# Graph attention with experts: three PSUM banks in a ring for the maxima's score pieces, one bank for all contexts

**Profiler page.** The page is one execution under the profiler, slowest core; times in us unless marked ns, Lnnn a source line. Parts: engine busy times, 40 slices in busy tenths (PEclk is TensorE's granted clock), DMA queues, the critical chain, the costliest instruction groups (busy, mean ns, idle before and its releaser), DMA issues. The chain is left out here.

```text
span 1022.0 us, 20745 instructions
## 1 busy us (share of the span) xinstructions
PE 940.2 (92%) x6686; PEld 571.0 (56%) x6750; DVE 675.5 (66%) x2002; ACT 726.5 (71%) x913; POOL 550.1 (54%) x485
## 2 busy tenths in 40 slices
PE   2797999999999999999999999989958999999993
PEld 1364444444444444444444455457646898898872
DVE  7787777887878887879787865646653644343331
ACT  4554999899999899998999985735513645545551
POOL 6647387767575767666666887201464423223311
PEclk9898999999999999999999999989986999999997
DMA  9597766754547544376466445771544322322323
GB/s 294 165 265 207 206 212 217 268 173 134 169 150 276 172 172 164 128 262 206 141 228 214 160 169 212 273 326 42 189 144 165 66 44 49 60 44 45 49 34 98
DMA packets 74298, 168.43 MB, mean 165 GB/s; under 512 B 13586, under 2 KB 42386, under 8 KB 68242
## 3 DMA queue, kind: packets, MB, share of 16 engines
q1 hardware_dynamic: 50354, 97.99, 29.5%
q0 software_dynamic: 19984, 67.93, 22.0%
q10 hardware_dynamic: 3856, 1.19, 0.5%
HBM read 120.84 MB, written 61.96 MB: 179 GB/s over the span
## 5 line engine op out<-in xcount | busy, mean ns | idle before, releaser
L1071 DVE CUSTOM_DVE_ANT_0 masked<-ps,maskA 128x512 f32<-128x512 f32 x512 | 346.2, 688 | 96.4 <-PE ps L1788 94.1
L1587 ACT ACTIVATE masked<-masked,negmax 128x2048 f32<-128x2048 f32 x128 | 256.6, 2005 | 33.5 <-DVE negmax L1077 30.6
L1788 PE MATMUL ps<-ks,qs 96*128 96x512 f32 x512 | 256.0, 534 | 13.1 <-DVE piecemax L1071 12.9
L1690 ACT ACTIVATE weights<-ps 128x1024 f32<-128x1024 f32 x256 | 248.5, 1009 | 19.7 <-PE ps L1813 19.2
L1811 PE MATMUL ps<-qs,ks 98*128 98x512 f32 x512 | 225.8, 500 | 0.6 <-DMA qs<-shift_lo 0.5
L1813 PE MATMUL ps<-maskB,identb 128*128 128x512 bf16 x448 | 176.0, 393 | 0.0
L1788 PEld LDWEIGHTS ps<-ks,qs 96*128 96x128 f32 x512 | 98.9, 193 | 96.2 <-DVE piecemax L1071 81.3
L957 POOL DMA_INDIRECT sum_rows<-y,ids x39 | 60.2, 1543 | 153.7 <-DVE y L1302 129.4
L1825 PE MATMUL ps<-weights,v_all 128*32 128x256 f32 x2048 | 137.1, 385 | 0.0
L797 POOL TENSOR_SCALAR maskB<-adjB 128x1024 bf16<-128x1024 int32 x32 | 116.5, 3642 | 37.4 <-DMA adjB<-in_adjT 34.0
L1813 PEld LDWEIGHTS ps<-maskB,identb 128*128 128x128 bf16 x512 | 50.0, 98 | 127.8 <-issue 125.3
(11 more groups left out here) (231 smaller groups left out, 1158.6 us busy)
## 6 DMA issues: line engine op xcount, KB each, us to landing
expert_rows<-pad_rows POOLq DMA_DIRECT2D x73, 272.0 KB, 5.9
split_weights<-whl POOLq DMA_DIRECT2D x36, 512.0 KB, 3.4
adjA<-in_adj SPq DMA_DIRECT2D x16, 1024.0 KB, 7.5
adjB<-in_adjT SPq DMA_DIRECT2D x32, 512.0 KB, 5.6
wall<-split_weights SPq DMA_DIRECT2D x16, 1024.0 KB, 16.3
wch<-in_w1T POOLq DMA_DIRECT2D x14, 512.0 KB, 5.6
wch<-in_w2T POOLq DMA_DIRECT2D x14, 512.0 KB, 5.9
xr<-expert_rows SPq DMA_DIRECT2D x16, 272.0 KB, 2.8
```

The lines of the kernel that those rows point to most:

```text
L1071: dve.tensor_tensor_reduce(masked[:, a % 2, k * 512:(k + 1) * 512], ps[:, u % 2, :], maskA[:, a, k * 512:(k + 1) * 512], 1.0, NO_EDGE, ALU ...
L1587: act.activation(masked[:, a % 2, :], masked[:, a % 2, :], ACT.Exp, bias=negmax[:, h % 2, a:a + 1], accum_out=rowsum[:, h % 4, a:a + 1]).t ...
L1690: act.activation(weights[:, j % 4, :, :], ps[:, 2 + 2 * (j % 2):4 + 2 * (j % 2), :], ACT.Exp).then_inc(weights_ready, 1)
L1788: pe.matmul(ps[:, u % 2, :], qs[0:KR, h % 4, a * P:(a + 1) * P], ks[0:KR, h, k * 512:(k + 1) * 512], start=True, stop=True)\
```

**Timings so far.**

- time, median of 3 runs: 1024.06 us (1023.26 to 1026.66)
- span of the profiled execution: 1022.0 us
- TensorE (PE) busy over the span: 940.2 us, 92%
- VectorE (DVE) busy: 675.5 us, 66%
- ScalarE (ACT) busy: 726.5 us, 71%
- GpSimd (POOL) busy: 550.1 us, 54%
- 300 to 500 us: PE, DVE, ACT, POOL busy: 196.4, 163.2, 186.6, 134.4 us of 200
- 300 to 500 us: granted TensorE clock: 1.00

**Reference program.**

```python
def _L0_gnn_ref(h_source, h_target, edge_mask, ...):
    hs = layer_norm(h_source, ln1_scale, ln1_bias)
    ht = layer_norm(h_target, ln1_scale, ln1_bias)
    q = (ht @ Wq + bq).reshape(T, H, HD) / jnp.sqrt(jnp.float32(HD))
    k = (hs @ Wk + bk).reshape(S, H, HD)
    v = (hs @ Wv + bv).reshape(S, H, HD)
    logits = jnp.einsum('thd,shd->hts', q, k)
    logits = jnp.where(edge_mask[None] != 0, logits, NEG)
    probs = jax.nn.softmax(logits, axis=-1)
    ctx = jnp.einsum('hts,shd->thd', probs, v).reshape(T, D)
    attn = ctx @ Wo + bo
    ht = layer_norm(ht + attn, ln2_scale, ln2_bias)
    return ht + jax.nn.gelu(ht @ W1) @ W2

x = x + _L0_gnn_ref(_layernorm(x), h_target, adj, ...)
x = x + _L0_ffn_ref(_layernorm(x)[None], gate_w, w1, b1, w2, b2)[0]
```

**Patch.** The pieces of pairs 2 to 31 now go through a ring of three banks (0, 1, 7) instead of two. The turned maxima of pairs 1 and later take one turn in the same ring, between pieces 7 and 8, so a pair has 17 slots. All contexts are kept in bank 6: even heads in its left 256 columns, odd heads in its right 256. The waits follow: a piece waits for the reading of what was three slots before it, which for piece 10 is `inv_turned`; the transpose waits for the reading of piece 5 in place of `context_summed`; the first part of a context waits for `context_summed` of the pair before it in place of `inv_turned`. On VectorE, `add_halves` moves from after piece 5 to after piece 3, and `turned_shift` from after piece 9 to after piece 7. TensorE's order of issue is the same.

```diff
@@ -121,6 +121,9 @@
         GATE_BANK = (2, 2, 2, 5)
         RANK_BANK = (3, 6, 6, 5)
         RANK_COL = 64
+        MAX_BANK = (0, 1, 7)
+        CTX_BANK = 6
+        SLOTS_PER_UNIT = 17
 
         def at(name, shape, dt, where):
 
@@ -418,6 +421,24 @@
         def wide(j):
 
             return 2 if j < NPAIR else 1
+
+        def ring_slot(n, u):
+
+            return SLOTS_PER_UNIT * (n - 2) + u + (1 if u >= 8 else 0)
+
+        def turn_slot(n):
+
+            return SLOTS_PER_UNIT * (n - 1) + 8
+
+        def piece_bank(n, u):
+
+            return u % 2 if n < 2 else MAX_BANK[ring_slot(n, u) % 3]
+
+        def turn_bank(n):
+
+            if n == 0:
+                return CTX_BANK
+            return MAX_BANK[2] if n == N - 1 else MAX_BANK[turn_slot(n) % 3]
 
         def tiles_to(j):
 
@@ -1036,13 +1057,13 @@
                 def turned_shift(n, par, turn):
 
                     dve.wait_ge(negmax_turned, n + 1)
-                    turned = ps[0:TPB, 6 + par, 0:P]
+                    turned = ps[0:TPB, turn_bank(n), 0:P]
                     dve.tensor_copy(shift_hi[:, par, :], turned).then_inc(shift_high, 1)
                     dve.wait_ge(shift_high, n + 1)
                     dve.tensor_tensor(shift_lo[:, par, :], turned, shift_hi[:, par, :].bitcast(F32),
                                       ALU.subtract).then_inc(shift_split, 1)
                     wait_apart(dve, sums_out[par], 16 * (turn + 1))
-                    dve.tensor_copy(inv_sb[:, par, :], ps[HD:HD + TPB, 6 + par, 0:P]).then_inc(inv_turned, 1)
+                    dve.tensor_copy(inv_sb[:, par, :], ps[HD:HD + TPB, turn_bank(n), 0:P]).then_inc(inv_turned, 1)
 
                 def invert_sums(n, slot, par):
 
@@ -1054,9 +1075,10 @@
 
                     dve.wait_ge(context_out[h % 2], 16 + 32 * (b * (H // 2) + h // 2))
                     dve.wait_ge(context_added, 4 * n + 6)
-                    dve.tensor_copy(part[:, :], ps[2 * HD:4 * HD, 6 + h % 2, 0:TB // 2]).then_inc(part_ready, 1)
+                    cols = slice(h % 2 * (TB // 2), (h % 2 + 1) * (TB // 2))
+                    dve.tensor_copy(part[:, :], ps[2 * HD:4 * HD, CTX_BANK, cols]).then_inc(part_ready, 1)
                     dve.wait_ge(part_ready, n + 1)
-                    dve.tensor_tensor(total[:, h % 2, :], ps[0:2 * HD, 6 + h % 2, 0:TB // 2],
+                    dve.tensor_tensor(total[:, h % 2, :], ps[0:2 * HD, CTX_BANK, cols],
                                       part[:, :], ALU.add)\
                         .then_inc(context_summed, 1)
 
@@ -1068,7 +1090,7 @@
 
                             at_least(dve, rowsum_ready, TPB * n + a - 1)
                         wait_apart(dve, maxima_scores, UNITS * n + u + 1)
-                        dve.tensor_tensor_reduce(masked[:, a % 2, k * 512:(k + 1) * 512], ps[:, u % 2, :],
+                        dve.tensor_tensor_reduce(masked[:, a % 2, k * 512:(k + 1) * 512], ps[:, piece_bank(n, u), :],
                                                  maskA[:, a, k * 512:(k + 1) * 512],
                                                  1.0, NO_EDGE, ALU.add, ALU.max,
                                                  piecemax[:, par, a, k:k + 1]).then_inc(maxima_read, 1)
@@ -1080,11 +1102,11 @@
 
                 def step(n, b, h):
                     def beside(u):
-                        if u == 5 and n:
+                        if u == 3 and n:
                             add_halves(n - 1, *divmod(n - 1, H))
                         elif u == 4:
                             invert_sums(n + 1, (n + 1) % 4, (n + 1) % 2)
-                        elif u == 9:
+                        elif u == 7:
                             turned_shift(n + 1, (n + 1) % 2, (n + 1) // 2)
                         if h == H - 3 and b + 1 < NB and u % UPT == UPT - 1:
 
@@ -1784,17 +1806,24 @@
                     if u == 0:
                         pe.wait_ge(q_in[h % 4], 48 * (b * (H // 4) + h // 4 + 1))
 
-                    at_least(pe, maxima_read, UNITS * n + u - 1)
-                    pe.matmul(ps[:, u % 2, :], qs[0:KR, h % 4, a * P:(a + 1) * P],
+                    if n < 2:
+                        at_least(pe, maxima_read, UNITS * n + u - 1)
+                    elif ring_slot(n, u) < 2:
+                        pe.wait_ge(maxima_read, UNITS * n + u - 1)
+                    elif ring_slot(n, u) == 2:
+                        pe.wait_ge(kq_split, 2 * DC * NG)
+                    elif ring_slot(n, u) - 3 == turn_slot(n - 1):
+                        pe.wait_ge(inv_turned, n)
+                    else:
+                        pe.wait_ge(maxima_read, UNITS * n + u - (1 if 8 <= u < 11 else 2))
+                    pe.matmul(ps[:, piece_bank(n, u), :], qs[0:KR, h % 4, a * P:(a + 1) * P],
                               ks[0:KR, h, k * 512:(k + 1) * 512], start=True, stop=True)\
                         .then_inc(maxima_scores, 1)
 
                 def turn_negmax(n, h):
                     wait_apart(pe, inv_ready, n + 1)
-                    wait_apart(pe, context_summed, n)
-                    if n == 1:
-                        pe.wait_ge(kq_split, 2 * DC * NG)
-                    pe.transpose(ps[0:HD + TPB, 6 + h % 2, 0:P], negmax[:, h % 2, :], ident[:, :])\
+                    pe.wait_ge(maxima_read, UNITS * (n + 1) + 6 if n + 1 < N else UNITS * N)
+                    pe.transpose(ps[0:HD + TPB, turn_bank(n), 0:P], negmax[:, h % 2, :], ident[:, :])\
                         .then_inc(negmax_turned, 1)
 
                 def key_scores(n, b, h, j):
@@ -1816,13 +1845,16 @@
                 def add_context(n, h, g):
 
                     if g == 0:
-                        pe.wait_ge(inv_turned, n + 1)
+                        if n == 0:
+                            pe.wait_ge(inv_turned, 1)
+                        else:
+                            pe.wait_ge(context_summed, n + 1)
                     pe.wait_ge(weights_ready, 8 * n + 2 * g + 3)
                     for j in (2 * g, 2 * g + 1):
                         for i in range(2):
                             for t in range(2):
                                 at = (2 * i + t) * HD
-                                mm = pe.matmul(ps[at:at + HD, 6 + h % 2, 0:TB // 2],
+                                mm = pe.matmul(ps[at:at + HD, CTX_BANK, h % 2 * (TB // 2):(h % 2 + 1) * (TB // 2)],
                                                v_all[:, 2 * j + i, h * HD:(h + 1) * HD],
                                                weights[:, j % 4, i, t * (TB // 2):(t + 1) * (TB // 2)],
                                                start=(j == 0), stop=(j == 7), tile_position=(0, at))
@@ -2000,9 +2032,10 @@
                         pe.wait_ge(gap_zeroed, 1)
                         pe.wait_ge(inv_ready, 1)
                         pe.wait_ge(kq_split, 2 * DC * NG - 1)
-                        pe.transpose(ps[0:HD + TPB, 6, 0:P], negmax[:, 0, :], ident[:, :]).then_inc(negmax_turned, 1)
+                        pe.transpose(ps[0:HD + TPB, CTX_BANK, 0:P], negmax[:, 0, :], ident[:, :]).then_inc(negmax_turned, 1)
                 pe.wait_ge(ones_ready, 16)
                 key_scores(0, 0, 0, 0)
+
                 for n in range(N):
                     b, h = divmod(n, H)
                     for j in range(8):
```

**After the run.** The edit cost 2.5% of the run time.

The changed kernel takes 1049.13 us (median of 5 runs, 1046.71 to 1054.43) against 1023.83 us before; the ratio is 1.0249 (95% interval 1.0226 to 1.0271). The prediction was 1013 us, faster.

The account below looks back on a forecast made before the run. Two engines, ScalarE (almost full) and TensorE, were taken to share the attention's bound. A ring gain of 0.6 us a pair less 0.25 left 0.35, over 31 pairs 11 us: 1024 - 11 = 1013 us, between 1003 and 1026.

Parts of the forecast that it names:

- TensorE's 0.41 us of idle behind a context: At the piece behind a context: a third bank ends this wait, moving pieces ahead about 0.25 us; ScalarE gains 0.6 us a pair.
- ScalarE's 30.6 us of idle for the negated maximum: Before ScalarE's row-sum exponential: 0.24 us each time; about 0.2 us less in three of a pair's four groups.
- The context would come 0.6 us too early for the sum: At the context's first part: the sum of the halves ends about 407.6, the context began at 407.02, so 0.6 us late.
- ScalarE would feel only 0.25 us of it: In a pair's fourth group: of the context's 0.6 us delay, perhaps 0.25 us reaches ScalarE, leaving 0.35 us gain a pair.
- The earlier turned shift would cost nothing: In VectorE's order: moving the turned shift earlier should cost nothing.
- The strongest way to the other side: In TensorE's order: full 0.6 us wait a pair, ring gains only 0.3; 9 us added, 1033 us; slower had chance 0.16.

**Why the prediction was wrong.**

**The cause, outright.** The change made the kernel slower by 25 us (1023.8 to 1049.1) by two waits that came with it, and the ring of three banks gave next to nothing back. With the sum of the halves made earlier and the rows stored earlier, so that both waits went or shrank, and with the ring, the shared context bank and the earlier turned shift kept, the kernel took 1023.0 us, a ratio of 0.9988 (0.9968 to 1.0007) to the kernel before. In that kernel's profiled execution 4.6 us of waiting for the rows were left, and the earlier turned shift alone had cost 0.4%, so a few us of gain by ring and bank may hide in the 1023.0; no run has them without the earlier shift.

**First wait: the context for the sum of the halves.** With all contexts in one bank, the first part of a context waits until VectorE has summed the context before. TensorE stood 0.54 us there, 15.8 us over 29 pairs in all, and the regular pair rose from 16.43 to 16.96 us. With the sum moved ahead, from after piece 3 to after piece 1 of a pair's 16, where it was ready in time, the regular pair was 16.43 us again and the kernel 1039.35 us. The Trainium skill, "PSUM — Partial Sum Buffer", section "PSUM bank collisions raise a hardware error", states that two engines must not be in one bank and the same quarter of its partitions at once, disjoint columns included. By that rule the wait itself can't be dropped when two contexts share a bank; no run here tried it.

**Second wait: the shifted rows at a change of block.** In three pairs TensorE stood 2.9 to 3.3 us for the rows that a DMA stacks under the queries. They were ready at 200.6 us, but SyncE's order has their stores behind a 1 MB mask load that was issued at 203.5, and they arrived at 211.2. The granted clock then fell to 0.62 for 9 us. Together these pairs were 17.2 us longer, 9.1 of them TensorE's waits for the rows. With the rows stored ahead of that load, they took 17.9 us each as before, the clock stayed at 1.00, and the kernel took 1035.9 us.

Point by point:

- *The prediction read TensorE's 0.41 us of idle behind a context as the wait of the ring of two for a reading.* This is the step that failed and turned the sign. The trace names VectorE's reading there because it ended at about that time. With three banks the gap is the same 0.41 us and the piece is still loaded 1.00 us after its context, also where the profile names no releaser. The gap comes with the context's matmuls; the traces fit a passage of TensorE from 32-column matmuls to full ones. The prediction booked 0.6 us a pair for it, 19 us over 31 pairs; the regular pair gained under 0.1 us once its new wait was gone (16.39 us against 16.43). The kernel before would have told: 110 of its 119 pieces behind a context are loaded at 1.00 us, the other nine are 3.8 us late in sum, all near a change of block, and behind the contexts that no piece follows the gap is 0.41 us as well. So the readings held TensorE there for at most 3.8 us in the whole attention, not 19, and the idle time of a weight load does not always name what the next matmul waited for.
- *ScalarE's 30.6 us of idle for the negated maximum would shrink by most of it.* It was 34.8 us after. The maximum is late because its fourth piece stands late in TensorE's order, behind a context and two sets of key scores, and the ring doesn't change that order. The key scores waited more for ScalarE's exponential than before: 16.9 us of idle ahead of their weight loads in the changed kernel, 3.4 us before. That these engines hold each other in a loop is read from the timeline and was not tested by itself.
- *The context would come 0.6 us too early for the sum.* Right in kind and in size: 0.54 us measured. The rows that it took this from are of another group, though: the maximum that ended at 406.69 and the context at 407.02 belong to the last four pieces of a pair. For the first four pieces, behind which the sum comes, the maximum ended at 410.74 and the context began at 411.13, which gives 411.62 for the sum and 0.5 us; the size came out right only because the groups of a pair repeat so evenly.
- *ScalarE would feel only 0.25 us of it.* Wrong: the pair grew by 0.53 us, all of it. TensorE was busy 196.4 of the 200 us from 300 to 500 in the kernel before, so a wait in its order had next to no slack to vanish in.
- *The earlier turned shift would cost nothing.* Half wrong. Alone on the kernel before it cost 0.4% (1026.8 us), with 1.1 to 1.2 us more in each of the three pairs at a change of block, where TensorE waited 1.5 us for the reading of a piece. With the wait for the halves, and SyncE's order as it stands, the changed kernel had the three stalls. The prediction looked at the regular pair only, and had no term for the pairs where the masks of the next block are made: 17.2 us in the profiled executions.
- *The strongest way to the other side was the wait in full, with a small gain of the ring, at 1033 us.* The mechanism was there, but the gain was none and the second wait was missing, so the measured 1049 us lay above it and above the range.

**What stays open.** With the wait for the halves and the turned shift left after piece 9, on the banks of before, the kernel took 1071.85 us: TensorE waited 16 times for the shifted rows, which then took 4.0 to 5.5 us from their store, where in the kernel before they were there within 3.4 us. With the shift after piece 7 it was 1052.54 us, with 3 such waits. Why the rows land late is not shown. At a change of block the changed kernel's rows took 6.7 us, with GpSimd's transfers of 512 KB issued just ahead of them; with the earlier turned shift alone the same stores, at the same distance behind the mask load but ahead of GpSimd's transfers, were read 4.8 us later without a wait. That points at GpSimd's transfers; no run isolates it. The regular pair without the ring was 17.19 us against 16.96 with it, so with the new waits in place the ring does shield TensorE, by 0.2 us a pair, but it gave the kernel before nothing that could be measured.

**What to carry to other kernels.**

A releaser that the profile names is what ended last, not what the engine needed: before a wait is booked as a gain, look for other places with the same interval but another releaser or none, and count how often the interval is longer than its shortest. Giving one use a third bank by making another share one moves the wait, and it matters where the new one lands: here a wait in the order of an engine without slack cost its full length in every round, and the same sum issued two pieces earlier cost the regular round nothing. Check a reordering also in the rare rounds that do extra work; three of 31 held 17 of the 30 us here.

**What the runs showed of the hardware.**

- Around a group of 16 matmuls of 32 columns, among full ones, TensorE's weight loads idle 0.35 us ahead and 0.41 us behind; the group takes 1.00 us from its start to the next full weight load, in 110 of 119 places of the kernel before, and the same where nothing but key scores follows.
- Two stores of 2 KB, issued 0.4 and 1.0 us behind a 1 MB load, with a 512 KB transfer of GpSimd issued 1.9 us ahead of the second, reached their reader 6.7 us after the second (204.5 to 211.2 us). With the load at the same distance but GpSimd's transfer 1.2 us behind the second store, the reader found the rows there after 4.8 us; in a regular pair of the kernel before, after 3.4 us.
- After a stall of TensorE of 3.3 us the granted clock over the next 9 us was 0.62 of full, mostly 1.2 GHz in place of 2.4. After regular waits of 0.54 us it stayed at full speed (1.00 from 200 to 220 us with the rows stored earlier and the wait for the halves kept).
